# Router logits in column tiles, routing ahead of attended values, spreads over two PSUM banks

## The chip, the cores and the metric

The kernel runs on one core of a Trainium2 chip. The metric is device time in microseconds (us); less is better. The core has five engines with in-order queues that meet only through semaphores: TensorE (PE, with its weight loads listed apart as PEld), VectorE (DVE), ScalarE (ACT), GpSimd (POOL) and SyncE (SP, which issues the transfers).

## The reference

Two batches of 512 tokens, 128 features. First a cross-attention (16 heads of 8, 32 keys) on the layer-normed tokens is added to x. Then a mixture of experts on the layer-normed sum is added:

```python
logits = xf @ gate_weight.T                 # 32 experts, fp32
scores = sigmoid(logits); sfc = scores + bias
# best 4 of 8 groups by their largest sfc, then the best 6 experts in them
tw = scores[chosen]; tw = 2.5 * tw / tw.sum()
routed = sum_e combine[:, e] * (silu(xf @ g_e.T) * (xf @ u_e.T)) @ d_e.T
out = x + routed + shared_expert(xf)
```

## The kernel before, in words

Features lie on partitions, 512 tokens of one batch form one row of 512 columns. The expert part is a list of 34 units, numbered n: 0 is the shared expert of batch 0, 1 to 16 its expert pairs, 17 to 32 the pairs of batch 1, and 33 its shared expert. A unit is worked through in these steps, each a function with its unit as argument:

- TensorE: gate(n) and up(n) (three products of 512 columns each, because every fp32 operand is split into a high and a low part of a faster format: high by high at L1009, low weight by high at L1010, high weight by low at L1013), spread(n) (L1218, one product that copies the routing weights of a pair to all partitions, only for the first 8 pairs of batch 0 and the first 4 of batch 1; the others come by transfer), and down(n) (three products again, the last needs the low part of h).
- ScalarE: silu(n) (L614), up_out(n) (L620, only units 1 to 3), high_part(n) (L630, the high part of h), high_weights(p) (L607, the high part of the weights of pair p).
- VectorE: gated(n) (L898), weighted(n) (L914, the product with the routing weights, which gives h).
- GpSimd: low_weights(p) (L476), gated(1) to gated(3) (L491), low_part(n) (L496).

Every engine's order is written out by hand. The stretch that the change touches is the one in which the attention of batch 1 and the start of the expert units of batch 0 overlap, 30 to 64 us in the profile. In it lie also:

- logits(b): three products of 512 columns with a stationary block of 128 x 32 (the router weights, split in gate_hi and gate_lo), into partitions 0 to 31 of bank 7. sigmoid(b) (L598) reads them, turn_scores(b) (L1147, four transposes) brings them back to token rows. ScalarE must load a table for the sigmoid and another for silu.
- route_groups, mark_groups, route_experts, route_weights (L832 to L881, VectorE) choose the experts and end in comb. turn_rows(b) (L1154) transposes comb, route_high (ScalarE) and route_low (L886, VectorE) split it into comb_t, which the spreads read, and rows(b) (ScalarE) copies it out for the transfers.
- head_sums(1, half) (L1105 and L1109, TensorE): fp32 products with 32 output rows, four of them in four different groups of 32 output partitions. attended(1, half) (L797, a reciprocal, and L798, VectorE) divides by them. project(1) (L1120) follows, then residual(1) (L809 to L815, VectorE), deviation(1) (L483, GpSimd, a power), shift_again (L821, VectorE), normalise_again (L577, ScalarE), turn_yn(1) (L1018) and logits(1).
- inject(b) (L1163) puts the tokens into the output accumulator.

There is one spread bank, bank 5. So spread(n) waits for weighted(n-1) and weighted(n) waits for spread(n). The waits:

```python
pe.wait_ge(h_ready, n - 1 if pair > 1 else NEAR[0])      # spread(n), L1215
dve.wait_ge(spread_done, b * NEAR[0] + pair)             # weighted(n), L907
pe.wait_ge(h_lo_ready, n + 1)                            # down(n), L1232, before its last product
act.wait_ge(down_done, n - 1)                            # high_part(n), L629
```

## Time and profile before

| | us |
|---|---|
| median of 3 runs | 119.79 (119.76 to 120.94) |
| the profiled execution | 120.17 |
| its span in the trace | 118.4 |
| PE busy | 106.4 (90%) |
| DVE busy | 81.4 (69%) |
| POOL busy | 79.8 (67%) |
| ACT busy | 73.7 (62%) |

1.77 us of the profiled execution lie outside the span of the trace. The granted TensorE clock is full over the whole span. Busy shares are means over stages: the engine that a stage waits for is read from the chain of waits and the timeline. A row of the timeline has the start, the duration, the engine, the line, the operation, what it writes and reads, how many instructions were merged, and in brackets the idle time of the engine before it with what ended it. The products of TensorE overlap, so the distance from one start to the next is what one costs, not its duration. An fp32 product (not split) shows as two records.

### The profile page before, as it was taken

The page shows a single profiled execution, that of the slowest core. Times are in us where ns is not written, and L with a number is a line of the kernel's source. Part 1 is how long each engine was busy: PE and PEld are TensorE (multiplying, and loading weights), DVE is VectorE, ACT ScalarE, POOL GpSimd, SP SyncE. Part 2 cuts the span into 40 slices and gives each one's busy share as a digit, 9 for nine tenths or more (in the row PEclk, how much of TensorE's full clock was granted, in tenths as well). Part 3 has the DMA queues.
Part 4 walks back from the last instruction along what each step waited for, and adds up shares of the span by engine and source line. Part 5 has one row for each costly group of instructions (what it writes and reads, how often), then busy time and mean ns, then how long its engine had stood idle before and what let it go on. Part 6 is the DMA issues. An engine that isn't in the chain of part 4 may idle for free.

```text
span 118.4 us, 1761 instructions
## 1 busy us (share of the span) xinstructions
PE 106.4 (90%) x527; PEld 74.9 (63%) x527; DVE 81.4 (69%) x211; ACT 73.7 (62%) x139; POOL 79.8 (67%) x88
## 2 busy tenths in 40 slices
PE   5979878792999899999989999999999999999990
PEld 1434433461568576668857787787788878888850
DVE  0489878987199999765860999976673587667510
ACT  5063799409999867578789754494643664746501
POOL 6859998927149996997694985472645696574710
PEclk9999999999999999999999999999999999999999
DMA  4999700000000002555400000001666663000002
GB/s 83 297 375 435 305 0 0 8 0 0 0 0 0 3 3 48 211 168 189 121 0 0 0 6 3 0 0 42 201 210 206 203 197 120 3 0 0 0 0 89
DMA packets 4889, 10.43 MB, mean 88 GB/s; under 512 B 848, under 2 KB 1104, under 8 KB 4752
## 3 DMA queue, kind: packets, MB, share of 16 engines
q1 hardware_dynamic: 4736, 10.20, 25.4%
q10 hardware_dynamic: 144, 0.13, 0.3%
q8 instruction: 4, 0.07, 0.2%
q14 instruction: 5, 0.04, 0.1%
HBM read 9.67 MB, written 0.66 MB: 87 GB/s over the span
## 4 chain that ended last, share of the span: by engine, by line
PE 55%; DVE 20%; ACT 8%; POOL 8%; DMA 3%; issue 3%; DVEq 0%; ACTq 0%
PE bank L1013 16%; PE bank L1009 16%; PE bank L1010 15%; DVE routes L797 6%; POOL q_lo L496 4%; DMA routes<-x_tok_dram 3%; POOL w_lo L476 2%; DVE stats L753 2%; PE bank L1018 2%; POOL rstd L483 1%; DVE att_t L798 1%; ACT routes L569 1%; ACT yn L577 1%; DVE q_lo L781 1%; ACT q_hi L587 1%
## 5 line engine op out<-in xcount | busy, mean ns | idle before, releaser
L496 POOL TENSOR_TENSOR q_lo<-h,q_hi 128x512 fp32r<-128x512 f32 x31 | 40.1, 1299 | 21.0 <-ACT q_hi L630 20.9
L630 ACT ACTIVATE q_hi<-h 128x512 fp32r<-128x512 f32 x31 | 19.5, 630 | 19.7 <-PE bank L1013 15.1
L1009 PE MATMUL bank<-yn_hi,w_hi 128*128 128x512 f32 x68 | 27.7, 408 | 0.0
L1013 PE MATMUL bank<-yn_lo,w_hi 128*128 128x512 f32 x68 | 26.8, 395 | 0.0
L1010 PE MATMUL bank<-yn_hi,w_lo 128*128 128x512 f32 x68 | 26.8, 395 | 0.0
L614 ACT ACTIVATE act_g<-bank 128x512 f32<-128x512 f32 x34 | 20.1, 592 | 4.4 <-PE bank L1013 3.9
L898 DVE TENSOR_TENSOR bank<-bank,act_g 128x512 f32<-128x512 f32 x20 | 13.9, 697 | 12.4 <-ACT act_g L614 6.8
L476 POOL TENSOR_TENSOR w_lo<-raw_w,w_hi 128x384 fp32r<-128x384 f32 x17 | 16.9, 1013 | 4.8 <-ACT w_hi L607 4.8
L1009 PEld LDWEIGHTS bank<-yn_hi,w_hi 128*128 128x128 f32 x68 | 12.8, 188 | 3.6 <-DVE h L914 0.7
L1013 PEld LDWEIGHTS bank<-yn_lo,w_hi 128*128 128x128 f32 x68 | 12.8, 188 | 3.2
L1010 PEld LDWEIGHTS bank<-yn_hi,w_lo 128*128 128x128 f32 x68 | 12.8, 188 | 2.6
L914 DVE TENSOR_TENSOR h<-bank,routes 128x512 f32<-128x512 f32 x20 | 13.8, 690 | 0.7
L1013 PE MATMUL bank<-q_lo,w_hi 128*128 128x512 f32 x32 | 12.9, 402 | 0.6 <-POOL q_lo L496 0.4
L1010 PE MATMUL bank<-q_hi,w_lo 128*128 128x512 f32 x32 | 12.7, 396 | 0.0
L1009 PE MATMUL bank<-q_hi,w_hi 128*128 128x512 f32 x32 | 12.6, 395 | 0.0
L914 DVE TENSOR_TENSOR h<-raw_w,bank 128x512 f32<-128x512 f32 x12 | 8.2, 684 | 3.2 <-PE bank L1218 2.9
L797 DVE RECIPROCAL routes<-bank 128x256 f32<-128x256 f32 x4 | 7.0, 1752 | 2.7 <-PE bank L1109 2.7
L898 DVE TENSOR_TENSOR raw_w<-bank,act_g 128x512 f32<-128x512 f32 x10 | 6.9, 689 | 2.6 <-ACT act_g L614 2.6
L556 ACT ACT_TABLE_LOAD x6 | 7.7, 1283 | 0.9 <-PEq L1385 0.8
L607 ACT ACTIVATE w_hi<-raw_w 128x384 fp32r<-128x384 f32 x17 | 8.0, 525 | 0.0
L1013 PEld LDWEIGHTS bank<-q_lo,w_hi 128*128 128x128 f32 x32 | 6.0, 188 | 2.7 <-POOL q_lo L496 1.4
L1239 PE MATMUL bank<-warm 128*128 128x512 bf16 x15 | 6.3, 566 | 1.4 <-POOL warm L427 1.4
(149 smaller groups left out, 154.1 us busy)
## 6 DMA issues: line engine op xcount, KB each, us to landing
routes<-route_rows_dram SPq DMA_DIRECT2D x40, 128.0 KB, 2.9
raw_w<-weights_dram SPq DMA_DIRECT2D x2, 576.0 KB, 6.6
raw_w<-weights_dram SPq DMA_DIRECT2D x1, 1152.0 KB, 11.2
raw_w<-weights_dram SPq DMA_DIRECT2D x1, 960.0 KB, 8.9
routes<-x_tok_dram SPq DMA_DIRECT2D x2, 256.0 KB, 4.3
small<-small_dram SPq DMA_DIRECT2D x1, 288.0 KB, 5.1
small<-small_dram SPq DMA_DIRECT2D x1, 257.0 KB, 3.9
out_t_dram<-att_t SPq DMA_DIRECT2D x1, 256.0 KB, 4.0
```

Source lines behind the costliest of these rows:

```text
L476: nc.gpsimd.tensor_tensor(w_lo[pair][:], raw_w[:, pair * W_PAIR:(pair + 1) * W_PAIR], w_hi[pair][:].bitcast(F32), ALU.subtract).then_inc(w ...
L496: nc.gpsimd.tensor_tensor(h_lo[n % 2], product_of(n), h_hi[n % 2].bitcast(F32), ALU.subtract).then_inc(h_lo_ready, 1)
L556: nc.scalar.activation(act_scratch[:], eps_col[:], func).then_inc(table, 1)
L607: nc.scalar.activation(w_hi[pair][:], raw_w[:, at:at + W_PAIR], ACT.Copy).then_inc(w_hi_ready, 1)
L614: nc.scalar.activation(act_g[n % 2][:], gate_bank[n % 2][:], ACT.Silu).then_inc(silu_ready, 1)
L630: nc.scalar.activation(h_hi[n % 2], product_of(n), ACT.Copy).then_inc(h_hi_ready, 1)
L797: step(nc.vector.reciprocal(inverse[:, cols], where[:, 2 * P:4 * P]))
L898: nc.vector.tensor_tensor(out, up_bank[n % 2][:], act_g[n % 2][:], ALU.mult).then_inc(gu_ready, 1)
L914: nc.vector.tensor_tensor(h[n % H_BUFS][:], product, route, ALU.mult).then_inc(h_ready, 1)
L1009: nc.tensor.matmul(out, lhs_t[0], rhs[0], start=start, stop=False)
L1010: nc.tensor.matmul(out, lhs_t[1], rhs[0], start=False, stop=False)
L1013: return nc.tensor.matmul(out, lhs_t[0], rhs[1], start=False, stop=stop)
```

## The change

The router weights are no longer split: gate_hi, gate_lo, their two semaphores, and the two instructions that made them (one on ScalarE, one on GpSimd) go. logits(b) is now eight fp32 products of 128 columns: four token tiles, each in its own group of 32 output partitions, first with the high part of the tokens, then with the low part. The sigmoid works on 128 x 128, and one transpose brings the scores back. Spreads alternate between bank 7 and bank 5. The orders of four engines change in the stretch from the routing of batch 0 to unit 8.

```diff
--- before.py
+++ after.py
@@ -150,9 +150,7 @@
         yn = sb("yn", [P, T])
         yn_hi = sb("yn_hi", [P, T], F32R)
         yn_lo = sb("yn_lo", [P, T], F32R)
-        gate_hi = sb("gate_hi", [P, EXPERTS], F32R)
-        gate_lo = sb("gate_lo", [P, EXPERTS], F32R)
-        score_t = sb("score_t", [EXPERTS, T])
+        score_t = sb("score_t", [P, B, P])
         sfc = sb("sfc", [P, B, TPB, EXPERTS])
         g_pad = GROUPS + TOP_GROUPS
         e_pad = EXPERTS + 8 - TOP_K
@@ -205,7 +203,7 @@
         acc = [bank[0], bank[1]]
         gate_bank = [bank[2], bank[4]]
         up_bank = [bank[6], bank[3]]
-        spread_bank = bank[5]
+        spread_bank = [bank[7], bank[5]]
         def score_bank(b, t):
             return bank[6 + (b + t) % 2]
@@ -265,8 +263,6 @@
         xn_dve_ready = sem("xn_dve_ready")
         kv_read = sem("kv_read")
         small_hi_ready = sem("small_hi_ready")
-        gate_hi_ready = sem("gate_hi_ready")
-        gate_lo_ready = sem("gate_lo_ready")
         xn_lo_ready = per_batch("xn_lo_ready")
         q_lo_ready = per_batch("q_lo_ready")
         smax_ready = per_batch("smax_ready")
@@ -506,9 +502,6 @@
             with_bias(0)
             values(0)
             values(1)
-            pool.wait_ge(gate_hi_ready, 1)
-            nc.gpsimd.tensor_tensor(gate_lo[:], part("gate"), gate_hi[:].bitcast(F32),
-                                    ALU.subtract).then_inc(gate_lo_ready, 1)
             with_bias(1)
             nc.gpsimd.memset(g_max[:], SENTINEL).then_inc(pads_set, 1)
             nc.gpsimd.memset(masked[:], SENTINEL).then_inc(pads_set, 1)
@@ -533,11 +526,11 @@
             low_weights(10)
             gated(3)
             low_weights(11)
+            low_weights(12)
+            low_weights(13)
+            low_part(1)
+            low_part(2)
             deviation(1, 0, 4, 1)
-            low_weights(12)
-            low_part(1)
-            low_weights(13)
-            low_part(2)
             for n in range(3, UNITS):
                 if n not in RAW_DOWN:
                     low_part(n)
@@ -595,7 +588,7 @@
             def sigmoid(b):
                 act.wait_ge(logits_done[b], 1)
-                nc.scalar.activation(row(score_t, b), router_bank[b][0:EXPERTS, :],
+                nc.scalar.activation(score_t[:, b], router_bank[b][:, 0:P],
                                      ACT.Sigmoid).then_inc(sigmoid_ready[b], 1)
             def high_weights(*pairs):
@@ -647,8 +640,6 @@
             nc.scalar.activation(k_hi[:], k_ps[:, 0:B * KEYS], ACT.Identity, bias=part("bk")).then_inc(k_hi_ready, 1)
             normalise(0, (2, 3))
             evacuate(row(xn_hi, 0), xn_bank[0][:], xn_t_done[0], 1, xn_hi_ready[0])
-            act.wait_ge(small_in_s[1], 16)
-            nc.scalar.activation(gate_hi[:], part("gate"), ACT.Copy).then_inc(gate_hi_ready, 1)
             query(0)
             deviation(1)
             normalise(1, range(TPB))
@@ -667,13 +658,12 @@
             exps(1, 3)
             evacuate(stretch(yn_hi, 0, 2, 4), yn_bank[0][1][:, 2 * P:4 * P], yn_t_done[0], 2, yn_hi_ready[0])
             load_table(ACT.Sigmoid)
+            sigmoid(0)
             evacuate(stretch(y, 0, 0, 2), proj_bank[0][0][:, 0:2 * P], yn_ready[0], 2, y_ready[0])
             evacuate(stretch(y, 0, 2, 4), proj_bank[0][1][:, 2 * P:4 * P], yn_ready[0], 4, y_ready[0])
-            sigmoid(0)
             load_table(ACT.Silu)
-            high_weights(6)
             silu(0)
-            high_weights(7, 8, 9)
+            high_weights(6, 7, 8, 9)
             silu(1)
             high_part(0)
             up_out(1)
@@ -681,12 +671,12 @@
             silu(2)
             up_out(2)
             high_weights(11)
+            route_high(0)
             silu(3)
+            rows(0)
             up_out(3)
+            silu(4)
             high_weights(12, 13)
-            route_high(0)
-            silu(4)
-            rows(0)
             silu(5)
             high_weights(14)
             silu(6)
@@ -905,7 +895,7 @@
                     dve.wait_ge(h_lo_ready, n - H_BUFS + 1)
                 if spread_out(n):
                     dve.wait_ge(spread_done, b * NEAR[0] + pair)
-                    route = spread_bank[:]
+                    route = spread_bank[(b * NEAR[0] + pair - 1) % 2][:]
                 else:
                     i = pair - NEAR[b] - 1
                     dve.wait_ge(routes_in[b][i], 2 * 16)
@@ -951,26 +941,26 @@
             low_of(stretch(yn_lo, 0, 2, 4), stretch(yn_hi, 0, 2, 4), yn_bank[0][1][:, 2 * P:4 * P], yn_hi_ready[0], 2,
                    yn_lo_ready[0])
             dve.wait_ge(pads_set, 2)
-            attended(1, 0)
             route_groups(0)
+            mark_groups(0)
             gated(0)
-            mark_groups(0)
             route_experts(0)
             route_weights(0)
+            attended(1, 0)
+            route_low(0)
             attended(1, 1)
-            route_low(0)
+            weighted(1)
             gated(4)
+            weighted(2)
             residual(1, 0, 4, 1)
-            weighted(1)
             gated(5)
-            shift_again()
-            weighted(2)
+            weighted(3)
             gated(6)
-            weighted(3)
             weighted(4)
             gated(7)
             weighted(5)
             gated(8)
+            shift_again()
             weighted(6)
             weighted(7)
             gated(9)
@@ -1129,23 +1119,25 @@
             def logits(b):
-                pe.wait_ge(gate_lo_ready, 1)
+                pe.wait_ge(small_in_s[1], 16)
                 pe.wait_ge(yn_hi_ready[b], 2 - b)
                 if b == 0:
                     pe.wait_ge(probs_ready[1], HG)
                 else:
-                    pe.wait_ge(comb_rows_ready[0], 1)
-                    pe.wait_ge(comb_lo_ready, 1)
-                out, lhs_t, rhs = router_bank[b][0:EXPERTS, :], (gate_hi[:], gate_lo[:]), (row(yn_hi, b), row(yn_lo, b))
-                high(out, lhs_t, rhs)
-                pe.wait_ge(yn_lo_ready[b], 2 - b)
-                low(out, lhs_t, rhs).then_inc(logits_done[b], 1)
+                    pe.wait_ge(h_ready, NEAR[0] - 1)
+                for rows in (yn_hi, yn_lo):
+                    if rows is yn_lo:
+                        pe.wait_ge(yn_lo_ready[b], 2 - b)
+                    for t in range(TPB):
+                        last = nc.tensor.matmul(router_bank[b][t * EXPERTS:(t + 1) * EXPERTS, 0:P], part("gate"),
+                                                tile_of(rows, b, t).bitcast(F32), start=rows is yn_hi,
+                                                stop=rows is yn_lo)
+                last.then_inc(logits_done[b], 1)
             def turn_scores(b):
                 pe.wait_ge(sigmoid_ready[b], 1)
-                for t in range(TPB):
-                    last = nc.tensor.transpose(router_scores(b)[:, t], tile_of(score_t, b, t), ident[0:EXPERTS, 0:EXPERTS])
-                last.then_inc(score_back[b], 1)
+                nc.tensor.transpose(router_scores(b).rearrange("p t e -> p (t e)"), score_t[:, b],
+                                    ident[:]).then_inc(score_back[b], 1)
             def turn_rows(b):
@@ -1208,14 +1200,15 @@
             def spread(n):
                 b, pair = unit(n)
-                if n == 1:
+                if pair == 1:
                     pe.wait_ge(pick_set, 1)
+                    pe.wait_ge(comb_lo_ready, b + 1)
+                    pe.wait_ge(comb_rows_ready[b], 1)
+                elif n == 2:
                     pe.wait_ge(att_ready[1], 2)
                 else:
-                    pe.wait_ge(h_ready, n - 1 if pair > 1 else NEAR[0])
-                if pair == 1:
-                    pe.wait_ge(comb_lo_ready, b + 1)
-                nc.tensor.matmul(spread_bank[:], pick_r[:, (pair - 1) * P:pair * P], comb_t[:],
+                    pe.wait_ge(h_ready, n - 2 if pair > 2 else NEAR[0])
+                nc.tensor.matmul(spread_bank[(b * NEAR[0] + pair - 1) % 2][:], pick_r[:, (pair - 1) * P:pair * P], comb_t[:],
                                  start=True, stop=True).then_inc(spread_done, 1)
             def down(n):
@@ -1291,27 +1284,28 @@
             turn_yn(0, 2, 4)
             logits(0)
             gate(0)
+            turn_scores(0)
             head_sums(1, 0)
-            turn_scores(0)
+            up(0)
             head_sums(1, 1)
-            up(0)
             inject(0)
             gate_up(1)
             gate_up(2)
+            turn_rows(0)
             gate_up(3)
             down(0)
-            turn_rows(0)
             gate_up(4)
+            spread(1)
+            gate(5)
             project(1, 0, 4, 2)
-            gate_up(5)
+            up(5)
+            spread(2)
             gate(6)
-            spread(1)
             up(6)
-            spread(2)
+            spread(3)
             gate(7)
-            spread(3)
+            down(1)
             up(7)
-            down(1)
             spread(4)
             gate(8)
             down(2)
```

## Rows read from the trace of the kernel before

**Rows 1.** Busy time by stretch: engine, busy us (instructions), clock, DMA share, GB/s.

```profile
64.00:70.00 6.00, 6.00 (x28) 4.85 (x27) 4.66 (x22) 4.21 (x9) 4.81 (x5) 1.00 0.00 0
...
100.00:110.00 10.00, 10.00 (x45) 8.07 (x44) 6.70 (x10) 6.12 (x10) 6.02 (x6) 1.00 0.00 1
```

**Rows 2.** The chain that ended last: start us, us, what.

```profile
47.14 0.99 POOL w_lo L476
...
48.13 1.26 POOL q_lo L496
...
54.42 1.04 ACT yn L577 x3
...
59.40 1.25 POOL q_lo L496
...
60.70 0.50 PE bank L1013
```

**Rows 3.** Timeline, router and attention sums, 30 to 35 us.

```profile
29.79 0.39 PE L1009 MATMUL bank<-yn_hi,gate_hi 128*32 128x512 f32 x1 [0.52 <-ACT yn_hi L582]
...
30.25 0.39 PE L1013 MATMUL bank<-yn_lo,gate_hi 128*32 128x512 f32 x1
...
30.94 0.39 PE L1013 MATMUL bank<-yn_lo,w_hi 128*128 128x512 f32 x1
...
31.12 0.64 ACT L582 ACTIVATE routes<-bank 128x256 f32<-128x256 f32 x2
...
31.26 0.64 PE L1105 MATMUL bank<-routes,v_own 128*32 128x256 f32 x8
...
31.64 0.57 ACT L598 ACTIVATE score_t<-bank 32x512 f32<-32x512 f32 x1
...
31.72 0.61 PE L1109 MATMUL bank<-routes,local_head 128*32 128x256 f32 x8
...
32.23 1.28 ACT L556 ACT_TABLE_LOAD   x1
...
32.47 1.76 DVE L797 RECIPROCAL routes<-bank 128x256 f32<-128x256 f32 x1 [2.32 <-PE bank L1109]
...
34.05 0.58 ACT L614 ACTIVATE act_g<-bank 128x512 f32<-128x512 f32 x1
```

**Rows 4.** Timeline of DVE, routing to the first weighted product.

```profile
34.60 0.28 DVE L836 TENSOR_TENSOR sfc<-bank,small 128x128 f32<-128x128 f32 x1
...
40.09 0.29 DVE L879 TENSOR_TENSOR comb<-chosen,bank 128x128 f32<-128x128 f32 x1
...
42.53 0.68 DVE L886 TENSOR_TENSOR comb_t<-bank,comb_t 32x512 fp32r<-32x512 f32 x1
...
43.85 0.68 DVE L809 TENSOR_TENSOR routes<-bank,routes 128x512 f32<-128x512 f32 x1
...
46.15 0.69 DVE L914 TENSOR_TENSOR h<-raw_w,bank 128x512 f32<-128x512 f32 x1
```

**Rows 5.** Timeline of POOL, its dense run and its idle microsecond.

```profile
34.22 2.97 POOL L476 TENSOR_TENSOR w_lo<-raw_w,w_hi 128x384 fp32r<-128x384 f32 x3 [4.29 <-ACT w_hi L607]
...
46.13 1.01 POOL L483 TENSOR_TENSOR rstd<-var_eps,minus_half 128x4 f32<-128x4 f32 x1 [1.01 <-DVE var_eps L815]
```

**Rows 6.** Timeline of PE: projection, spread(2), down(3), down(7), router of batch 1.

```profile
42.55 1.16 PE L1120 MATMUL bank<-small,att_t 128*128 128x128 f32 x8
...
46.89 0.19 PEld L1218 LDWEIGHTS bank<-comb_t,pick_r 128*128 128x128 f32 x1 [0.59 <-DVE h L914]
...
53.39 0.39 PE L1013 MATMUL bank<-q_lo,w_hi 128*128 128x512 f32 x1
...
59.86 0.39 PE L1010 MATMUL bank<-q_hi,w_lo 128*128 128x512 f32 x1
...
61.03 0.40 PE L1009 MATMUL bank<-yn_hi,gate_hi 128*32 128x512 f32 x1
...
63.65 0.43 PE L1147 MATMUL bank<-ident,score_t 32*128 32x32 f32 x4
```

## The prediction

> **What bounds the kernel now.** I read the busy time by stretch first. From 64 us to the end TensorE is busy in every microsecond, at full clock [rows 1]; only a last stretch of a few microseconds follows it. What TensorE has to do there is the same before and after, but for the router of batch 1. So the end moves by two things alone: when TensorE's last wait ends, and how much TensorE work behind that wait is saved.
>
> The chain of waits [rows 2] gives the last wait: down(7) has its second product at 59.86 [rows 6], which frees TensorE at 60.09 (0.23 us from start to start: the split products start at 29.79 and, two further, at 30.25 [rows 3]), and its third starts at 60.70, when GpSimd has made low_part(7). Walk it back: low_part(7) at 59.40, behind ScalarE's normalise_again at 54.42 [rows 2] with silu(9) and high_part(6). ScalarE came there from high_part(5), which waits for down(3), last product at 53.39 [rows 6]. down(3) stands at the end of a solid TensorE run that began with a short wait for low_part(2), GpSimd's work again. And GpSimd ran without a gap from 34.22 to 45.12, idled 1.01 us for the variance of batch 1, and ran on from 46.13 [rows 5]: power 1.01, low_weights(12) 0.99, low_part(1) 1.26 [rows 2, 5]. So between 34 and 50 us GpSimd is the bound, and one idle microsecond lies in it.
>
> **What the change does, part by part.** First, the split of the router weights goes. It sits before 14 us, and GpSimd later idles 4.29 us before 34.22 [rows 5]: worth nothing; if that idle time were gone it would be some tenths.
>
> Second, logits(0). Before: three starts from 29.79 to 30.25 and the next product 0.23 later, 0.7 us in all [rows 3]. No row has eight fp32 products of 128 columns in column tiles. The nearest is head_sums: four of 256 columns with 32 output rows, 31.26 to 31.72, 0.46 us [rows 3]. Eight of 128 have the same number of columns: 0.46. The full-width row is 8 records in 42.55 to about 43.47, four products, so 0.23 each [rows 6]; eight one after the other would be 1.84. I take 0.46, the row with the same tiles, and keep 1.84 as the other end. In both cases batch 0 is covered first by the table load: ScalarE isn't free before 31.12 [rows 3].
>
> The rows show a small price around such tiles: from the last ordinary start at 30.94 to 31.26 are 0.32 us, 0.09 more than a step [rows 3], and I allow 0.08 for the way back. The Trainium skill (TensorEngine Tiling, Key Properties) says that changing the tiling mode drains TensorE; the row agrees, at about 0.09 us. Logits before had no such gap (three even starts), so the new ones cost 0.46 + 0.17 = 0.63 against 0.70.
>
> Third, the sigmoid goes ahead of the two copies of y and has 128 columns for 512. ScalarE: 512 columns 0.57, two copies of 256 together 0.64 [rows 3]; a straight line gives 0.2 for 128 columns. New order: sigmoid 31.12, copies 31.32 to 31.96, table load 31.97 (before 32.23), silu(0) 33.38 instead of 34.05 [rows 3]. But high_weights(6) now stands behind silu(0) instead of ahead of it: its weights come at 34.38 instead of 34.15, and GpSimd's dense run starts 0.23 later, at 34.45.
>
> Fourth, routing goes ahead of attended(1, 0). TensorE turns the scores (one transpose) at about 31.5, ahead of head_sums(1, 0), and VectorE starts to route at 31.85. From sfc at 34.60 to the end of comb at 40.38 [rows 4] are 5.8 us with gated(0) in it; new end 37.7. turn_rows stands ahead of gate_up(3), which TensorE reaches at 37.65: 0.1 us lost, for 0.7 lost before at the same place. Then attended(1, 0), 2.2 us (reciprocal 1.76 [rows 3] and the product), to 39.9; route_low 0.68 [rows 4] to 40.6; attended(1, 1) to 42.85, just where it was. TensorE has then done gate_up(4), spread(1) and gate(5) and waits 0.35 for it. project lasts 0.92 [rows 6].
>
> Fifth, the residual goes behind weighted(1), gated(4) and weighted(2). weighted(2) waits for spread(2), which stands behind project and up(5): 45.05. The residual block takes 43.85 to 46.15, 2.3 us [rows 4]: 45.75 to 48.05, and gated(5) ends at 48.75, 1.3 us later than now. Behind gated(5) wait silu(7), and up(7) on TensorE, which gets there at 48.85. The slack is 0.1 us.
>
> Sixth, GpSimd. Its list to low_part(1) is now w_lo 6 to 8, low_part(0), three gated, w_lo 9 to 13, low_part(1), and the power comes two places later. The dense run of 10.9 us starts at 34.45: 45.35; two w_lo of 0.98 and one low part of 1.25: low_part(1) ends at 48.6, low_part(2) at 49.85, and the variance has been there since 47.9, so the idle microsecond is gone. That is 1.01 - 0.23 = 0.78 us sooner for everything from low_part(3) on.
>
> TensorE meets low_part(1) sooner, since down(1) now stands ahead of up(7): it gets there at 47.65 and waits 1.0 us to 48.65. From there it is solid to down(3): up(7) 0.7, spread(4), gate(8), down(2), spread(5), up(8), down(3) up to its last start, 3.34. Last start 52.7 for 53.39: 0.7 sooner. high_part(5), normalise_again, silu(9), high_part(6), low_part(6), w_lo, low_part(7) follow as now, with shift_again (moved behind gated(8), done by 53.25) in time. The last wait ends at 59.97 instead of 60.70: **0.73 us**.
>
> Seventh, two spread banks. spread(n) no longer waits for weighted(n-1), and waits such as that of spread(2) go: its weight load sat idle 0.59 us for h before 46.89 [rows 6]. This is worth nothing by itself, since TensorE then waits longer for GpSimd; if GpSimd weren't the cover, it would be up to 0.59 us at such a place. The first spread has a new wait, on the copy of rows(0), since bank 7 held the router: that copy ends near 41.3 and spread(1) comes at 41.65. For batch 1 it meets the same copy with next to no slack, 0.05 us. SyncE starts the transfers of the far pairs 2.5 us sooner.
>
> Eighth, behind the last wait: logits(1) 61.03 onwards 0.63 for 0.70; turn_scores(1) is one transpose. Before, four starting at 63.65 with 0.09 ahead and 0.10 behind, 0.55 together; one costs 0.09 and a gap of 0.08: 0.17. **0.45 us** in all for batch 1.
>
> Sum: 0.73 + 0.45 = 1.18 us. The profiled execution had 120.17, span 118.4; it becomes 119.0 with a span of 117.2. It stood 0.4 above the median of 119.79, so against the median I forecast 118.6.
>
> **Rivals.** (A) The forecast, 118.1 to 119.1 by itself (the sigmoid between 0.2 and 0.32 us, the slack of 0.1 at up(7) and of 0.05 in batch 1, and steps that I read to 0.05 each). (B) VectorE takes GpSimd's place: the residual block in front of gated(5) leaves 0.1 us of slack at up(7), and if the routing runs 0.4 us later than I walked, TensorE waits that long there. For it: the slack; against it: TensorE waits for GpSimd at down(1) anyway. The first term shrinks from 0.73 to about 0.3: 119.0 to 119.3. (C) Weight loads of column tiles aren't hidden. With 128 columns there are four passes and each could show a load of some 0.1 us (the gap of 0.09 at 31.26 [rows 3] is the nearest row): +0.4 at logits(1), 119.0. Against it: head_sums has eight loads in 0.46 us, no room for them. The Trainium skill (TensorE: Matmul & The Clock Gate, What overlaps and what doesn't) says that loads overlap products in flight only where the row group differs, and here it doesn't; by that rule (C) would hold, and the head_sums rows speak against it. (D) The small column tiles don't run side by side: 1.84 us for each logits. The scores of batch 0 come at 31.9 instead of 31.12, high_weights(6) and so GpSimd start 0.75 later, the first term is gone; logits(1) is 1.84 + 0.17 against 0.70, 1.31 lost, 0.38 back from the transpose: 0.9 slower, 120.7. It decides from the point where eight tiles cost more than 1.2 us. Against it: 0.46 for head_sums, in one row for four tiles. (E) The gain is larger: GpSimd starts no later than now, 0.23 more, and TensorE's wait at down(7), 0.6 us long now, shrinks by most of its length as well: 117.9. It needs ScalarE or GpSimd to be ahead of the walk there, and nothing in the rows says so.
>
> **Numbers.** (A) 0.55, (B) 0.15, (C) 0.10, (D) 0.08, (E) 0.12. The predicted time is that of (A), 118.6. The range 117.6 to 119.7 takes in (A), (B), (C), (E) with the spread of the runs and leaves out (D). A measurement of this kernel tells about 1% from no change, 1.2 us, and the forecast lies at that very bound, so half of (A) counts as faster, with (E) and a little of (B) and (C): 0.45. Within 1%: half of (A), (B), (C) and most of (D): 0.49. Slower: 0.06, the worse part of (D) and what I haven't seen.
>
> **What the profile after would show.** GpSimd without a gap from about 34.45 to 50.8, with the power behind low_part(2). A wait of TensorE of about 1 us at down(1) for low_part(1), and one near 59.4 to 60.0 for low_part(7). comb ready at 37.7 and not 40.4. logits as two groups of starts 0.23 us apart, 16 records. If (B), TensorE waits at up(7) for VectorE; if (D), the logits take over 1.2 us. The prediction would be wrong above all if TensorE isn't solid behind the last wait, or if a table load or copy on ScalarE that I put in order is late.

## The result and the profile after

The changed kernel's 20 executions have a median of 119.82 us (118.68 to 122.08); 20 of the kernel before have 121.10 (119.74 to 122.41). The ratio of times is 0.9889, 95% interval 0.9852 to 0.9925: 1.1% faster. (The ratio leaves out executions more than 1.5% above the fastest of their kernel; the medians keep them.) The forecast was 118.6 in a range of 117.6 to 119.7, 1.0% faster. So the difference of the medians, 1.28 us, came near the 1.18 forecast, and the absolute time lies outside the range, since the kernel before has a median of 121.1 and not 119.79.

The executions stand on four levels, and the granted TensorE clock tells them apart:

| changed kernel, 20 executions | us | span, us | mean granted clock |
|---|---|---|---|
| 8 | 118.68 to 118.80 | 116.9 to 117.1 | 0.997 to 1.000 |
| 7 | 119.73 to 119.98 | 118.0 to 118.3 | 0.984 to 0.986 |
| 2 | 120.99, 121.12 | 119.2, 119.4 | 0.971 |
| 3 | 122.01 to 122.08 | 120.2 to 120.3 | 0.957 |

The profiled execution is on the lowest level: 118.78 us, span 117.0, against 120.17 and 118.4 before. All spans below are at full clock unless I say otherwise. The kernel before at full clock had spans of 118.0 or 118.1 in 21 of 24 later executions; its profiled one was 0.3 to 0.4 late from the start, because its x landed later. The first statistics of the two profiles, before and after, show it:

```profile
4.52 0.87 DVE L753 BATCH_NORM_STATS2 stats<-routes 128x6 f32<-128x128 f32 x4 [4.52 <-DMA routes<-x_tok_dram]
```

```profile
4.05 0.87 DVE L743 BATCH_NORM_STATS2 stats<-routes 128x6 f32<-128x128 f32 x4 [4.05 <-DMA routes<-x_tok_dram]
```

At the logits the shift is 0.37 us (29.79 [rows 3], 29.42 below), so 0.37 is to be taken off every forecast instant before it is compared. Without it the change is worth about 1.05 us at full clock (spans of 118.05 and 117.0).

The router and the first score rows after, in the timeline (start, duration, engine, line, operation, merged count):

```profile
29.42 0.42 PE L1132 MATMUL bank<-yn_hi,small 128*32 128x128 f32 x8 [0.52 <-ACT yn_hi L575]
29.84 0.43 PE L1132 MATMUL bank<-yn_lo,small 128*32 128x128 f32 x8
...
30.75 0.26 ACT L591 ACTIVATE score_t<-bank 128x128 f32<-128x128 f32 x1
30.90 0.65 ACT L575 ACTIVATE routes<-bank 128x256 f32<-128x256 f32 x2
31.06 0.33 PE L1139 MATMUL bank<-ident,score_t 128*128 128x128 f32 x1
31.49 0.29 DVE L826 TENSOR_TENSOR sfc<-bank,small 128x128 f32<-128x128 f32 x1 [1.71 <-PE bank L1139]
```

The sigmoid starts when the table is there, 30.75 (forecast 31.12 - 0.37), and occupies ScalarE for 0.15 before the copies follow, where I took 0.2. Routing starts at 31.49 (forecast 31.48).

GpSimd after:

```profile
34.04 2.97 POOL L472 TENSOR_TENSOR w_lo<-raw_w,w_hi 128x384 fp32r<-128x384 f32 x3 [4.47 <-ACT w_hi L600]
...
46.85 2.53 POOL L492 TENSOR_TENSOR q_lo<-h,q_hi 128x512 fp32r<-128x512 f32 x2
49.34 1.00 POOL L479 TENSOR_TENSOR rstd<-var_eps,minus_half 128x4 f32<-128x4 f32 x1
50.32 1.29 POOL L492 TENSOR_TENSOR q_lo<-h,q_hi 128x512 fp32r<-128x512 f32 x1
```

One run without a gap from 34.04 to 51.6, the power inside it. The idle 1.01 us of [rows 5] is gone.

TensorE after, at its two waits and behind them:

```profile
46.97 0.39 PE L1000 MATMUL bank<-q_hi,w_lo 128*128 128x512 f32 x1
48.17 0.50 PE L1003 MATMUL bank<-q_lo,w_hi 128*128 128x512 f32 x1 [0.82 <-POOL q_lo L492]
...
52.23 0.40 PE L1003 MATMUL bank<-q_lo,w_hi 128*128 128x512 f32 x1
...
58.70 0.39 PE L1000 MATMUL bank<-q_hi,w_lo 128*128 128x512 f32 x1
59.54 0.50 PE L1003 MATMUL bank<-q_lo,w_hi 128*128 128x512 f32 x1 [0.45 <-POOL q_lo L492]
59.96 0.43 PE L1132 MATMUL bank<-yn_hi,small 128*32 128x128 f32 x8
60.21 0.40 PE L1132 MATMUL bank<-yn_lo,small 128*32 128x128 f32 x8
60.54 0.66 PE L1155 MATMUL bank<-ident,routes 128*128 128x128 f32 x4
60.95 0.48 PE L999 MATMUL bank<-yn_hi,w_hi 128*128 128x512 f32 x1
...
62.44 0.27 PE L1139 MATMUL bank<-ident,score_t 128*128 128x128 f32 x1
62.46 0.48 PE L999 MATMUL bank<-q_hi,w_hi 128*128 128x512 f32 x1
```

From start to start TensorE stands 1.2 us at down(1), 0.97 of it waiting, for low_part(1), and 0.84 at down(7), 0.61 of it waiting, for low_part(7). Its last wait ends at 59.54 for 60.70 [rows 2]: 1.16 sooner, 0.37 of it the late start of the other profile, so 0.79 for 0.73 forecast. The b4 run below, the kernel before with idle products, gives the same 0.79 without the correction: its x landed at 4.10 and its last wait ends at 60.33.

```profile
60.33 0.50 PE L1013 MATMUL bank<-q_lo,w_hi 128*128 128x512 f32 x1 [0.44 <-POOL q_lo L496]
```

From the end of the last wait (59.54) to the first product of down(8) are 2.92 us; before they were 3.31 (60.70 to 64.01), of which [rows 6] show the logits and the four transposes: 0.39 for 0.45 forecast. The other rows of before for this stretch are the inject, the product behind it, and the first product of down(8):

```profile
61.72 0.60 PE L1163 MATMUL bank<-ident,routes 128*128 128x128 f32 x4
62.08 0.48 PE L1009 MATMUL bank<-yn_hi,w_hi 128*128 128x512 f32 x1
...
64.01 0.50 PE L1009 MATMUL bank<-q_hi,w_hi 128*128 128x512 f32 x1
```

The two terms add up to 1.18, but the spans at full clock differ by 1.05. What is lost lies further on, at spread(17), the first spread of batch 1. Before:

```profile
78.97 0.57 ACT L582 ACTIVATE comb_rows<-bank 32x512 f32<-32x512 f32 x1
...
79.34 0.40 PE L1013 MATMUL bank<-yn_lo,w_hi 128*128 128x512 f32 x1
79.35 0.19 PEld L1218 LDWEIGHTS bank<-comb_t,pick_r 128*128 128x128 f32 x1
...
79.58 0.39 PE L1218 MATMUL bank<-comb_t,pick_r 128*128 128x512 f32 x1
```

After:

```profile
77.41 0.57 ACT L575 ACTIVATE comb_rows<-bank 32x512 f32<-32x512 f32 x1
...
77.78 0.39 PE L1003 MATMUL bank<-yn_lo,w_hi 128*128 128x512 f32 x1
...
78.10 0.19 PEld L1211 LDWEIGHTS bank<-comb_t,pick_r 128*128 128x128 f32 x1 [0.36 <-issue]
78.13 0.47 PE L1211 MATMUL bank<-comb_t,pick_r 128*128 128x512 f32 x1
...
78.44 0.39 PE L999 MATMUL bank<-q_hi,w_hi 128*128 128x512 f32 x1
```

spread(17) now waits for the copy of rows(1), which ends at 77.98. Before, its weight load ran at 79.35, ahead of that copy's end at 79.54. From the product ahead of the spread to the one behind it are 0.66 us (77.78 to 78.44) for 0.47 before (79.34 to 79.81): **0.2 us lost**. The profile calls the gap "issue" and names no releaser; that it is the new wait is read from the code and from the other runs. a1 and b4, which do not have this wait, take 0.47 and 0.46 there, while a2, b3 and c3, which have it, take 0.65 or 0.66. 1.18 less 0.2 is 0.98, and the rest to 1.05 is steps of a few hundredths.

### The profile page after: what moved, and what is told of

It reads as the page before. It is cut to its first block, busy times and chain, and to the rows that moved or that the text cites. A ratio compares the mean times of both kernels' runs of the same rounds, so it can differ in the third digit from the quotient of the medians.

```text
span 117.0 us, 1798 instructions
## 1 busy us (share of the span) xinstructions
PE 105.7 (90%) x547; PEld 75.1 (64%) x547; DVE 81.3 (69%) x211; ACT 73.0 (62%) x138; POOL 79.5 (68%) x87
## 4 chain that ended last, share of the span: by engine, by line
PE 55%; POOL 14%; ACT 12%; DVE 8%; DMA 5%; issue 3%; SPq 1%; ACTq 0%
PE bank L1003 16%; PE bank L999 15%; PE bank L1000 15%; POOL w_lo L472 8%; DMA small<-small_dram 5%; POOL q_lo L492 3%; ACT L549 3%; DVE routes L787 3%; POOL raw_w L487 2%; ACT routes L562 1%; PE bank L1211 1%; ACT yn L570 1%; DVE q_lo L771 1%; ACT q_hi L580 1%; DVE smax L778 1%
```

## The experiments

They settle two things: whether each term of the sum is what I said, and where the four levels come from. Several kernels carry idle products, called so below: products of zeros on TensorE whose result nobody reads.

| kernel | executions | span at full clock | median us | before beside it: median (at full clock) | ratio to before (95%) |
|---|---|---|---|---|---|
| changed kernel | 20 | 116.9 to 117.1 | 119.82 | 121.10 (6 of 20 by time) | 0.9889 (0.9852 to 0.9925) |
| a1_router_only | 10 | 117.8 | 121.01 | 121.25 (4 of 19) | 0.9972 (0.9924 to 1.0021) |
| a2_order_only | 4 | 117.6 to 117.8 | 119.48 | 121.25 (4 of 19) | 0.9883 (0.9803 to 0.9963) |
| a3_one_bank | 10 | none seen | 120.69 | 121.25 (4 of 19) | 1.0008 (0.9966 to 1.0050) |
| a4_power_back | 4 | none seen | 125.34 | 121.25 (4 of 19) | none |
| b1_warm | 12 | 116.9 to 117.1 | 118.74 | 120.92 (11 of 29) | 0.9888 (0.9844 to 0.9932) |
| b4_before_warm | 12 | 118.0 to 118.4 | 119.82 | 120.92 (11 of 29) | 0.9963 (0.9922 to 1.0004) |
| b2_w14_later | 10 | 116.5 | 119.57 | 120.92 (11 of 29) | 0.9909 (0.9865 to 0.9954) |
| b3_warm_w14 | 6 | 116.5 to 116.7 | 118.36 | 120.92 (11 of 29) | 0.9879 (0.9818 to 0.9941) |
| c1_one_bank_warm | 9 | 117.5 to 117.8 | 119.60 | 119.84 (9 of 13) | 0.9973 (0.9927 to 1.0019) |
| c2_power_back_warm | 3 | none seen | 123.93 | 119.84 (9 of 13) | 1.0294 (1.0213 to 1.0376) |
| c3_one_group_warm | 3 | 120.1 | 121.88 | 119.84 (9 of 13) | 1.0151 (1.0086 to 1.0216) |
| c4_all | 4 | 116.3 to 116.4 | 118.07 | 119.84 (9 of 13) | 0.9835 (0.9772 to 0.9897) |

The runs were made in three sets, a, b and c, each on another chip with the kernel before beside it, and the kernel before had another median in each. So a median is compared only with one of its own set.

The ratios have wide intervals, since each kernel's executions are a mixture of levels. For steps of a few tenths the spans at one clock are the better measure.

**a1_router_only.**

```diff
 # on the kernel before
-high(out, lhs_t, rhs)
 ...
-low(out, lhs_t, rhs)
+for rows in (yn_hi, yn_lo): for t in range(TPB):
+    matmul(router_bank[b][t * EXPERTS:(t + 1) * EXPERTS, 0:P], part("gate"), tile_of(rows, b, t) ...)
 ...   # also the 128 x 128 sigmoid and the single transpose
```

> The kernel before with the new router alone: eight fp32 products in column tiles, the 128 x 128 sigmoid, one transpose. No order is changed, one spread bank. My theory (GpSimd bounds the middle, and its idle microsecond for the variance is where the gain of batch 0 lies): in batch 0 nothing, TensorE's last wait stays near 60.7 us; behind it the router of batch 1 saves 0.4, so the span is 118.0 at full clock. Rival (the shorter sigmoid and products help batch 0 as well): last wait 0.4 sooner, span 117.6. Rival (the change of tiling mode costs more than the products save): 118.4 or more.

One of ten executions had full clock: 117.8. That is 0.2 to 0.3 under the 118.0 to 118.1 of the kernel before, less than the 0.4 I gave batch 1 and nothing to spare for batch 0. It is a single execution; at clock 0.984 to 0.986 the spans are 119.0 to 119.2 for 119.0 to 119.5. The new router alone is worth little.

**a2_order_only.**

```diff
 # on the changed kernel: router of before (gate_hi, gate_lo, 3 products of 512 columns,
 # sigmoid of 32 x 512, 4 transposes); all orders and both spread banks as changed
```

> The changed kernel with the old router (three split products of 512 columns, the 32 x 512 sigmoid, four transposes), all orders and both spread banks as changed. My theory: the longer sigmoid stands ahead of silu's table load, so the high weights of pair 6 and GpSimd's dense run start 0.35 later, and batch 1 loses 0.4: span 117.7 at full clock against 117.0. Rival (order doesn't matter, the router is the gain): 118.3. Rival (order is all of it): 117.0.

117.6 to 117.8: the forecast. The orders alone are worth 0.3 to 0.4. Router and orders together are worth 1.05, not the 0.6 of the two alone (0.25 and 0.35). With the orders as changed, the shorter sigmoid counts in batch 0 too. In a2's profile it holds up ScalarE for 0.47 (30.91 to 31.38) where the changed kernel takes 0.15, and GpSimd's dense run starts at 34.49 for 34.04, 0.32 of it the sigmoid:

```profile
34.49 2.96 POOL L476 TENSOR_TENSOR w_lo<-raw_w,w_hi 128x384 fp32r<-128x384 f32 x3 [4.76 <-ACT w_hi L607]
```

With the orders of before, GpSimd still idles for the variance, 1.00 us in b4's profile and 0.80 in a1's, and an earlier start of its run is lost in that idle time. This last step is my reading: a1 has no profile at full clock.

**a3_one_bank** and **c1_one_bank_warm.**

```diff
-spread_bank = [bank[7], bank[5]]
+spread_bank = [bank[5], bank[5]]
-    pe.wait_ge(h_ready, n - 2 if pair > 2 else NEAR[0])
+    pe.wait_ge(h_ready, n - 1)
-spread(1); gate(5); project(1, 0, 4, 2)
+gate(5); project(1, 0, 4, 2); spread(1)   # which also waits for att_ready[1]
```

> The changed kernel with one spread bank again, so spread(n) waits for weighted(n-1), and spread(1) stands behind project, because that bank holds attention sums until then. My theory: TensorE's cover is GpSimd, so only the later weighted(1) and with it gated(5) cost something: up(7) waits 0.2 to 0.3, span 117.3. Rival (two banks carry the gain): the waits of spread on h are back at 0.3 each, last wait 1 us later, span 118.0.

> a3_one_bank (one spread bank, spread(1) behind project) with the twelve idle products of b1_warm, to read it at full clock. a3 was 0.85 above the changed kernel where both had lost the same 3.4 us of clock, against my 0.3. Theory: at full clock too the cost is 0.8, span 117.8, and the trace shows VectorE's weighted(1) and gated(5) late, and TensorE waiting for h ahead of spreads. Rival (GpSimd covers it when the clock is full): span 117.3.

a3 had no execution at full clock; at 0.983 to 0.986 its spans are 118.4 to 119.1, the changed kernel's at the same clock 118.0 to 118.3. c1 reads it at full clock: 117.5 to 117.8 for 116.9 to 117.1, a cost of 0.5 to 0.8. Four of its five executions there are at 117.5 or 117.6, so the cost is nearer 0.5 to 0.6, between my 0.8 and the rival's 0.3. VectorE, timeline of c1:

```profile
44.22 0.69 DVE L904 TENSOR_TENSOR h<-raw_w,bank 128x512 f32<-128x512 f32 x1 [1.55 <-PE bank L1210]
...
48.33 0.69 DVE L888 TENSOR_TENSOR raw_w<-bank,act_g 128x512 f32<-128x512 f32 x1
```

weighted(1) waits 1.55 us for a spread that stands behind project. gated(5) comes at 48.33 for 47.43 in the changed kernel; 0.27 of this is a late start of c1's profile, whose scores row stands at 31.76 for 31.49. TensorE's wait at down(1) ends at 48.74 for 48.17, and its last wait at 60.19 for 59.54, 0.65 later with the same 0.27 in it. My price of nothing for the second bank was wrong: bank 7 is free earlier than bank 5, and this lets spread(1) go ahead of project. The two parts of this edit (the bank, and the place of spread(1)) can't be told apart by it.

**a4_power_back** and **c2_power_back_warm.**

```diff
 low_weights(11)
+deviation(1, 0, 4, 1)
 low_weights(12)
-low_weights(13); low_part(1); low_part(2); deviation(1, 0, 4, 1)
+low_part(1); low_weights(13); low_part(2)
```

> The changed kernel with GpSimd's order of before: the power ahead of the low weights of pair 12. VectorE now has the variance only at 47.5, so GpSimd idles from 44.9 to 47.5. My theory (GpSimd is the bound up to down(1)): low_part(1) ends 2.5 us later, down(3) about 2.0 later, span 119.0. Rival (TensorE or VectorE is the bound there and GpSimd has slack): under 0.5 us, span 117.0 to 117.5.

> a4_power_back with the twelve idle products. a4 fell to half clock twice, the second time behind a wait of 3.46 us at down(1). Theory: the first fall goes, the long wait at down(1) stays near 3 us and may still pull the clock down; span 119.7 where it doesn't, 120.8 where it does. Rival (the order of GpSimd costs only by way of the clock): 117.5.

a4 at clock 0.986 has a span of 121.0, the changed kernel 118.0 to 118.3: about 2.9 more, where I had forecast 2.0. GpSimd and TensorE of c2:

```profile
48.60 1.01 POOL L479 TENSOR_TENSOR rstd<-var_eps,minus_half 128x4 f32<-128x4 f32 x1 [2.62 <-DVE var_eps L805]
```

```profile
51.85 0.50 PE L1003 MATMUL bank<-q_lo,w_hi 128*128 128x512 f32 x1 [3.45 <-POOL q_lo L492]
```

GpSimd idles 2.62 us for the variance, and TensorE stands 3.45 at down(1). So GpSimd is the bound there, as the first term of the sum says. In c2 the clock falls behind that wait. Windows of c2 (stretch, its length, busy us and count of PE, PEld, DVE, ACT, POOL, then the granted clock):

```profile
50.00:51.00 1.00, 0.00 (x0) 0.00 (x0) 0.36 (x1) 0.00 (x0) 1.00 (x2) 1.00 0.64 215
51.00:52.00 1.00, 0.15 (x1) 0.15 (x2) 0.00 (x0) 0.00 (x0) 1.00 (x2) 1.00 0.77 201
52.00:53.00 1.00, 1.00 (x5) 0.81 (x6) 0.00 (x0) 0.55 (x1) 1.00 (x2) 0.98 0.47 174
53.00:54.00 1.00, 1.00 (x4) 0.81 (x3) 0.40 (x1) 0.08 (x1) 1.00 (x2) 0.50 0.69 238
```

0.50 is the lower of the two levels, 1.2 GHz for 2.4. Here it comes when TensorE has been busy again for 1.1 us, and it hits the work behind the wait. In a4's profile it comes at 50.9, while TensorE still stands (from 48.6 to 52.1):

```profile
51.00:51.50 0.50, 0.00 (x0) 0.00 (x0) 0.00 (x0) 0.00 (x0) 0.50 (x1) 0.50 0.64 225
```

All three executions of c2 fell at least once; its profiled one, 122.3 at clock 0.968, fell at 18.9 and at 52.9. My number for a fall, 120.8, was too low: 121.1 at clock 0.983, and 122.2 and 122.3 at 0.972 and 0.968. Without any fall it would be about 120.0, an estimate from 121.1 and the 1.1 of one fall. So the order of GpSimd costs about 3 us and not the 2.0 to 2.7 that I had forecast.

**b1_warm** and **b4_before_warm.** a2 and a3, profiled at clock 0.986, show where the ordinary fall lies. Windows of a3:

```profile
26.00:28.00 2.00, 0.61 (x6) 0.20 (x2) 1.74 (x9) 1.66 (x4) 1.39 (x3) 1.00 0.00 0
28.00:29.00 1.00, 0.44 (x2) 0.20 (x2) 0.73 (x2) 0.95 (x3) 1.00 (x2) 1.00 0.00 0
29.00:30.00 1.00, 0.68 (x16) 0.34 (x16) 0.42 (x1) 0.98 (x2) 0.46 (x1) 1.00 0.00 0
30.00:31.00 1.00, 1.00 (x11) 0.66 (x4) 0.00 (x0) 0.99 (x4) 0.00 (x0) 0.71 0.00 0
...
33.00:34.00 1.00, 1.00 (x10) 0.49 (x3) 0.93 (x10) 1.00 (x3) 0.06 (x1) 0.58 0.00 0
```

From 26 to 30 TensorE is busy 1.73 us of 4, with no wait longer than 1.27 us, and the half clock follows at 30.4 and ends near 33.8. In a1's profile it lasts from 28.4 to 35.2, twice as long, and begins inside the sparse stretch; the mean clock is 0.972. The edit:

```diff
 head_sums(0, 1)
+keep_warm(bank[6], 3)
 project(0, 0, 2, 1)
 ...
+keep_warm(bank[6], 5)
 turn_yn(0, 0, 2)
+keep_warm(bank[1], 2)
 turn_yn(0, 2, 4)
+pe.wait_ge(probs_ready[1], 2); keep_warm(bank[2], 2)
 logits(0)
```

> The changed kernel with twelve more idle products (zeros, 512 columns, bf16) on TensorE in its gaps between 21.6 and 29.4 us: three ahead of the first projection of batch 0, five and two ahead of the two transposes of yn, two ahead of the logits. They fit into the gaps as the trace has them. Theory H (the runs spread over 118.7, 119.9, 121.0 and 122.0 because TensorE falls to half clock for 3.4 us or twice that behind the sparse stretch from 26 to 30 us): the granted clock stays at full in nearly all runs, the median is 118.8, the spread of the fast runs under 0.3. Rival (the clock falls for another cause, and the sparse stretch has nothing to do with it): the same four levels as without, median near 119.8. Rival (idle products delay the real ones): all levels 0.3 to 0.5 higher.

> The kernel before with the same twelve idle products at the same places. Theory H: median 119.8 against 121.1 for the kernel before, nearly all runs at full clock; the difference to b1_warm is then the change alone, 1.1 us. Rival: no effect, median 121.

Nine of twelve executions of b1 are at full clock (118.64 to 118.85), fewer than the "nearly all" forecast, and three at 0.984 to 0.986; the median is 118.74, where the changed kernel, in its own set, had 119.82. b4: ten of twelve, median 119.82; beside them 11 of 29 executions of the kernel before were at full clock, median 120.92. In the whole set 23 of 30 executions with idle products kept full clock (b1, b3, b4) and 12 of 39 without (b2 and the kernel before). The lowest level did not move in either, so the idle products cost nothing. But the share also moves by itself: in the last set the kernel before, without idle products, kept full clock in 9 of 13, and c1 to c4 with them in 12 of 19 (c2, with its long wait, in none of 3). b1's own profile is one of the three that fell, and the fall has another place. Windows of b1:

```profile
17.00:18.00 1.00, 0.62 (x3) 0.24 (x2) 1.00 (x3) 1.00 (x4) 0.87 (x1) 1.00 0.00 0
18.00:19.00 1.00, 0.81 (x2) 0.32 (x2) 1.00 (x2) 1.00 (x4) 0.29 (x1) 1.00 0.00 0
19.00:20.00 1.00, 1.00 (x13) 0.58 (x16) 0.87 (x2) 1.00 (x3) 0.96 (x1) 0.63 0.00 0
```

From 17 to 19 TensorE is busy 1.43 us of 2, and the half clock lasts from 19.3 to 22.7. The other stretch, here about 1.1 us later, is filled (3.78 us of 4 from 27 to 31) and has no fall behind it.

**b2_w14_later** and **b3_warm_w14.**

```diff
-if n in (6, 8, 9):   # low_weights(14) behind low_part(6)
+if n in (7, 8, 9):   # behind low_part(7)
```

> The changed kernel with the low weights of pair 14 behind low_part(7) on GpSimd, not behind low_part(6). Theory (the last wait of TensorE, 0.6 us at down(7) from 58.9 to 59.5, is GpSimd's queue): low_part(7) starts when its high part is there, 0.4 to 0.5 sooner, span at full clock 116.5. Rival (ScalarE's high_part(7) comes no sooner, or TensorE waits for low_part(8) instead): under 0.1, span 117.0.

> b1_warm and b2_w14_later together. Theory: both hold and add up, median 118.3, all runs at full clock, about 1.3 to 2.3% faster than the kernel before and faster than the changed kernel. Rival (once GpSimd is ahead, another engine takes its place): 118.7.

The spans and the median came as forecast: 116.5 at full clock, and together a median of 118.36. b2's 116.5 is one execution; at clock 0.985 to 0.986 its spans are 117.5 to 117.9 for 118.0 to 118.3. That all executions of b3 would be at full clock did not come: four of six were. In b3 TensorE stands 0.43 from start to start at down(7) for 0.84 in the changed kernel, 0.20 of it still waiting; the wait at down(1) ends at 48.17, as there.

**c3_one_group_warm.**

```diff
-matmul(router_bank[b][t * EXPERTS:(t + 1) * EXPERTS, 0:P], ...)
+matmul(router_bank[b][0:EXPERTS, t * P:(t + 1) * P], ...)   # high and low part of a tile in turn
 ...   # also the 32 x 512 sigmoid and four transposes
```

> The changed kernel with the same eight fp32 products of 128 columns, but all into partitions 0 to 31, at different columns, one after the other (each tile's high and low part follow each other, so all wait for the low part), with the 32 x 512 sigmoid and four transposes; twelve idle products as in b1_warm. It prices what column tiles save. Theory: eight products cost 1.8 us at each logits for 0.5 in tiles; batch 0 loses about 1.2 ahead of the sigmoid (31.9 for 30.75) and GpSimd's run starts that much later, batch 1 loses 1.3 + 0.4 for the transposes: span 119.9. Rival (products of 32 output rows are cheaper than full ones, 0.11 each): 118.

120.1 for 119.9. Timeline of its second logits:

```profile
61.12 0.49 PE L1003 MATMUL bank<-q_lo,w_hi 128*128 128x512 f32 x1 [0.46 <-POOL q_lo L492]
61.54 0.41 PE L1131 MATMUL bank<-yn_hi,small 128*32 128x128 f32 x2
61.79 0.38 PE L1131 MATMUL bank<-yn_lo,small 128*32 128x128 f32 x2
...
63.10 0.38 PE L1131 MATMUL bank<-yn_lo,small 128*32 128x128 f32 x2
63.41 0.66 PE L1155 MATMUL bank<-ident,routes 128*128 128x128 f32 x4
```

0.22 us each, the price of a full-width product: 1.87 us to the next kind of work. In the changed kernel it is 0.58 (59.96 to 60.54), so the column tiles do run side by side. The gaps around them are not theirs: c3, with all products in one group, has the same 0.42 ahead (61.12 to 61.54; 59.54 to 59.96 in the changed kernel) and 0.31 behind, 0.09 more than a step each time.

**c4_all.**

```diff
 # on b3_warm_w14
+high_weights(6)
 silu(0)
-high_weights(6, 7, 8, 9)
+high_weights(7, 8, 9)
 query_low(1)
+keep_warm(bank[0], 1)
 ...   # 2, 1 and 1 more behind scores(1, 0), (1, 1), (1, 2)
```

> b3_warm_w14 with the high weights of pair 6 ahead of silu(0) again, and five more idle products between 15.6 and 18.7 us, since the three dips left in b1_warm have their half clock from 19.4 to 22.9 us in its profile, behind a sparse stretch. Theory: GpSimd starts 0.2 sooner, span 116.3 to 116.4 at full clock, all runs at full clock, median 118.1. Rival (silu(0) later costs what GpSimd gains): 116.6. Rival (the idle products delay the scores): 116.8 and more.

Span and median came as forecast. All four executions were at full clock, 118.04 to 118.10, but so were 9 of 13 of the kernel before in this set; the ratio to it is 0.9835 (0.9772 to 0.9897). It is the best kernel here: its span at full clock is 0.6 to 0.8 us under the changed kernel's and 1.6 to 1.8 under that of the kernel before. Four executions are too few to say that the falls never occur. TensorE's wait at down(1) ends at 47.94 for 48.17, so GpSimd did start 0.2 sooner. The 0.2 us lost at spread(17) is still there (0.66 from 77.13 to 77.79), and no run tried to win it back.

## Why the prediction was right and wrong

**The absolute time** was outside the range, by 0.12 us. The step that failed is the one that tied the sum to a base: "It stood 0.4 above the median of 119.79, so against the median I forecast 118.6". 119.79 is the median of three executions of which two were on the kernel's lowest level; the third, 120.94, was by its time on the next one, and I took it for scatter. Over 20 executions the median is 121.10, with 6 of 20 on the lowest level by their times. Behind the levels is the clock: 118.6 is right for the lowest level (118.7 measured) and says nothing of how often the kernel is on it. The profile's row of the granted clock was full in the one profiled execution, and I took that for all. That the difference of the medians, 1.28, lies so near the sum of 1.18 is in part luck: each median is taken over another mixture of levels, and at full clock the change is worth 1.05.

**The first term**, 0.73 for batch 0, came at 0.79. GpSimd's dense run, the missing idle microsecond, the wait at down(1) and the last wait at down(7) are where the walk put them; a4 and c2 show that GpSimd's order decides there. The sigmoid took 0.15 and not 0.2; the other 0.01 is less than I read the steps to.

**The second term**, 0.45 for batch 1, came at 0.39 to 0.41, but not where I put it. From the last wait's product to inject are 1.00 us (59.54 to 60.54); without the 0.33 that pass from such a product to the next one (60.70 [rows 2] to 61.03 [rows 6]) the logits cost 0.67, where I had 0.63. The inject behind them takes 0.41 (60.54 to 60.95) for 0.36 before (61.72 to 62.08). So the new logits cost 0.72 in all for the 0.70 of before and save nothing in batch 1, where I gave them 0.07. The saving is the transpose: it starts at 62.44 and the next product 0.02 later, with 0.32 to the one behind it, 0.11 together for the 0.17 I gave and the 0.55 of before. I took the gap of 0.09 ahead of such tiles for the drain of a change of tiling mode. The gap is there, but c3 has it with all products in one group, and the split logits of before, with 32 output rows too, have none (0.33 from 60.70 to 61.03, 0.23 from 61.49 to 61.72). So the four groups do not make it, and whether it is such a drain or belongs to the change from split to fp32 products is not settled here.

**The term that I put at nothing.** In the seventh step I saw the new wait of spread(17) on the copy of rows(1), found "next to no slack, 0.05 us", and charged nothing for it. It cost 0.2 us, and it is why 1.05 came at full clock and not 1.18. 0.05 is about the distance in the profile before from the copy's end (79.54) to the start of the spread's product (79.58). But the weight load stands behind the wait too, and it had run at 79.35, so the slack was short by 0.2 from the start.

**The rest of the seventh step** was wrong in its reasoning. I priced two spread banks at nothing because GpSimd was the cover. a3 and c1 give 0.5 to 0.8 for one bank with spread(1) behind project. What I missed, as I read it: the second bank isn't only about spreads following each other, it lets the first one be early, and without it VectorE is late with everything behind weighted(1). In the sum it did no harm, as the walk had spread(1) at its new place.

**The rivals.** (B), VectorE in place of GpSimd: did not come; up(7) started 0.34 after down(1)'s last product, the ordinary step behind a wait. (C), loads of column tiles in the open: did not come; eight tile products with 16 records took 0.58. The rule cited with it (the Trainium skill, TensorE: Matmul & The Clock Gate, What overlaps and what doesn't) would have made it about 1.0, an estimate from the +0.4 of (C), and this trace does not bear it out. (D), tiles one after the other: c3 built it, and it costs 3.1 us of span, 120.1 for 117.0, in the end more than the 0.9 over the kernel before that I had given (2.0 over its 118.05), since c3 also has four transposes, the long sigmoid and a first product that waits for the low part, which my (D) did not have. (E): b2 shows how it could have come, by one place in GpSimd's order.

**What a fall of the clock costs.** Half clock for some 3.4 us is 1.7 us of TensorE's work, and the level above is 1.1 us higher. b2's profile, which fell from 30.0 to 33.5, shows how it passes on, here at GpSimd:

```profile
38.13 1.29 POOL L492 TENSOR_TENSOR q_lo<-raw_w,q_hi 128x512 fp32r<-128x512 f32 x1 [1.22 <-ACT q_hi L623]
```

low_part(0) waits 1.22 us for its high part, which hangs on up(0) by way of gated(0). In the full-clock profile of the changed kernel it starts at 36.96 without a gap. From there GpSimd's run is 1.2 us late, and TensorE's wait at down(1) ends at 49.37 for 48.17. TensorE reaches that wait 1.3 us late, so the wait takes up only 0.1. Where the other 0.4 of the 1.7 us went, ahead of down(1), I did not follow.

## What to carry to other kernels

Before a forecast in tenths, look at every execution's time, not at the median of three: levels of equal distance point to something that is on or off, here TensorE's clock, and then the forecast is for one level and the share of executions on each is a second question. A stage in which TensorE is bound by others' short chains can cost a second time, through the clock behind it. Idle products in those gaps were free here, and in one set they took nearly as much off the median of the kernel before as the whole change (120.92 to 119.82, against 121.10 to 119.82); in the last set no such effect is seen. When a wait is added ahead of a product, its slack counts from the product's weight load and not from the product. For a reordering, find the engine without gaps (here GpSimd) and ask of each step only whether it moves that engine's start or its gaps.

## What the runs showed of the hardware

- The granted clock fell to 0.50, the lower of its two levels, in or behind stretches in which TensorE had little work or none: 1.73 us busy of 4 with no wait over 1.27 us (a3, from 26 to 30), 1.43 of 2 (b1, from 17 to 19), a wait of 3.45 us (c2) and one of 3.46 us (a4). It fell while TensorE was busy again in a3, b1 and c2, and while it still stood in a4. One fall lasted 3.4 us in a3 and b1, and 6.8 in a1.
- With the same instructions it fell in some executions and not in others: 8 of 20 of the changed kernel kept full clock throughout, 9 of 12 with idle products in those gaps, and the kernel before kept it in 4 of 19, 11 of 29 and 9 of 13 in the three sets. What decides in a single execution no run here shows.
- Products of 32 output rows and 128 columns in four groups of output partitions cost 0.25 us per four, at fp32, full clock (59.96 to 60.21); one after another in one group 0.22 each.
- Those fp32 products of 32 output rows have a gap of 0.09 us ahead and 0.08 to 0.09 behind, in four groups (59.54 to 59.96, 60.21 to 60.54) as in one (61.12 to 61.54, 63.10 to 63.41 in c3). The split ones of 32 output rows have none.
- A product that has to wait before its weight load cost 0.2 us more than one whose load was already done: 0.66 us for 0.47 over the spread and the step ahead of it, with the awaited copy ending 0.03 us before the product would have started (spread(17), copy's end 77.98, product due at 78.01, started at 78.13).
